# A state-space stage on eight NeuronCores: the convolution of the own half issued tap by tap, one more feed on ScalarE, the skip product earlier

## The chip, the cores and the metric

The kernel runs as one program on the 8 cores of one Trainium2 chip (two dies of four cores). The cores exchange nothing. The metric is the device time in microseconds (us) of the slowest core.

## The reference

The model takes x of 4 x 1024 x 128 in float32 and applies four layers, each on a layer norm of x and with a residual: a relu attention, a feed-forward layer with 8 routed experts and a shared one, a selective state space, and the same feed-forward layer again. The change touches only the third:

```python
x = resid * lax.rsqrt(jnp.mean(resid * resid, -1, keepdims=True) + EPS) * norm_w
skip = x @ skip_w.T
xe = x @ in_w.T                       # 256 channels
xc = causal depthwise convolution of xe over 4 tokens, + conv_b
xs = silu(xc)
delta = softplus(xs @ wd1.T @ wd2.T + wd2_b)
A = -exp(A_log)                       # 256 channels x 16 states
Bm, Cm = xs @ wb.T, xs @ wc.T         # 16 each
h = exp(delta * A) * h + (delta * xs) * Bm     # token by token
y = sum over the 16 states of h * Cm
y = (y + xs * W_D) * silu(skip)
return resid + y @ out_w.T
```

## The kernel before

Two cores share a batch element. Each produces 512 of its 1024 tokens, its own half (`own`, h = 1), and works through the other half (h = 0) only as far as it needs it: for the state at the border. The order of each engine's instructions is written out by hand, as a loop over 32 units with stages inserted at given indices. A unit is a pair of a half and one of the 16 states; units 0 to 15 are the other half, 16 to 31 the own half. Channels lie on partitions in two blocks (MT = 2), tokens along the free axis, so most instructions are 128 x 512 or 128 x 1024.

**Units of the other half.** ScalarE makes the decay of each block, the exponential of a suffix sum of delta (`decay`, L1391), in one of three PSUM banks psD. The feed, dx times the B row, is made by GpSimd with a row that SyncE loads broadcast from DRAM (L1181), or by VectorE with a row that TensorE spreads over the partitions into PSUM (L1501, then L1311; `FEED_ON_DVE` names these units). VectorE multiplies decay and feed and adds along the tokens (`shrink`, L1448), which gives the carry. A decay waits until the product three places before it has read its bank; a feed waits for the product four units back.

**Beside them,** the front part of the own half is computed: ScalarE normalises (L1078), TensorE turns (L1094), ScalarE writes xT (L1099), TensorE convolves (`convolve`, L1108: input projection and tap in one weight, four products of 128 x 128 by 512 tokens, accumulated in one bank for each channel block; block 0 when unit 0 is through, block 1 when unit 5 is, by `CONVOLVE_AT`), ScalarE applies Silu (L1113) between two activation table loads (L1410, L1413), TensorE lowers (L1119), ScalarE copies (`low_out`, L1124), SyncE stores the B and C rows (L1129) and reloads them one by one (L1135, L1340), TensorE raises z (L1140), ScalarE takes magnitude, exponential and logarithm (L1147, L1153, L1155), VectorE makes delta (L1161) and dx (`feed_own`, L1188). `AT_DECAY` gives the decay ahead of which ScalarE does each of its stages (two decays to a unit), `AT_UNIT` the unit for the others: on VectorE for `make_delta` and `feed_own`, on GpSimd for `residual` (L1082, L1364); `store` counts feeds on GpSimd. `WARM_OWN` is a number of bf16 products (L1551) whose result nobody reads, between the first two spreads and the third. `SPREAD_AT` says ahead of which stage of TensorE each spread for the other half goes.

**Units of the own half.** VectorE scans (L1462) decay and feed into one of four states. Feeds come from VectorE for units 16 and 18, from GpSimd for 17, and for the rest from ScalarE and TensorE: ScalarE scales the turned dx with a column of B, four instructions of 128 x 256 (L1400), two units ahead at most of what TensorE has turned back into the banks psF (`turn_feed`, L1544). The column of B and the turned dx are products of TensorE too (L1523, L1534), copied by ScalarE (L1422, L1427). GpSimd multiplies each state with the C row (`multiply_out`, L1329), and TensorE adds the parts up in psY (L1595), after it has started psY with the product with the diagonal of W_D (L1570). TensorE's loop over n sums part n and turns the feed of state n + 3 (`TURN_AHEAD`), block by block. Ahead of n = `SKIP_AT` it does the skip product (L1583), whose gate ScalarE makes after the last decay. At the end come the gate (L1489), the output product (L1605) and the residual sum (L1495).

Of the kernel before, what the change touches and what calls it, by code (L numbers as in the profile page):

```python
# [15 lines left out]
P = 128  # L16
TB = S // P
HALF = S // 2
# [10 lines left out]
ME, MN, MR, MC = 256, 16, 64, 4  # L29
MT = ME // P  # L30
# [938 lines left out]


SSM_RING, ROWS, PARTS_OUT, LAG = 4, 4, 3, 1
WARM_OWN = 4
BANKS = 3
PAD = 4
SOFT_STEPS = MT + 2
# [4 lines left out]
OWN = OWN_AT[0]  # L980


FEED_ON_DVE = {0, 1, 3, 7, 11} | {OWN + n for n in (0, 2)}
FEED_ON_ACT = {OWN + n for n in range(3, MN)}
FEED_BY = ["dve" if i in FEED_ON_DVE else "act" if i in FEED_ON_ACT else "pool" for i in range(len(UNITS))]
FEED_PLACE = [sum(FEED_BY[v] == FEED_BY[i] for v in range(i)) for i in range(len(UNITS))]
POOL_FEEDS, ACT_FEEDS = ([i for i in range(len(UNITS)) if FEED_BY[i] == by] for by in ("pool", "act"))
# [7 lines left out]

COLUMNS, DX_PARTS = 1, 2

FEEDS_AHEAD = {0: (0, 1), 1: (3,), 6: (7,), 9: (11,), 15: (16,)}
OUT_ON_DVE = MN - 1,

SKIP_AT = 10
OUT_ON_POOL = [n not in OUT_ON_DVE for n in range(MN)]
OUT_PLACE_POOL = [n for n in range(MN) if OUT_ON_POOL[n]]
OUT_PLACE = [sum(OUT_ON_POOL[v] == OUT_ON_POOL[n] for v in range(n)) for n in range(MN)]
# [2 lines left out]
EARLY_SPREADS = [i for i in range(OWN) if FEED_BY[i] == "dve"]  # L1007
OWN_SPREADS = [n for n in range(MN) if FEED_BY[OWN + n] == "dve"]

AT_DECAY = dict(normalise=3, xT_out=5, channels_out=15, low_out=16, magnitude=19, soften=21, columns=22, dx_out=34)  # L1010

SPREAD_AT = ("first", "first", "turn", "convolve") + ("last",) * (len(EARLY_SPREADS) - 4)

CONVOLVE_AT = 1, 6
AT_UNIT = dict(make_delta=14, feed_own=15, store=10, residual=18)


class StateSpace:
# [82 lines left out]
    def convolve(self, pe, h, e, psC):  # L1101

        pe.wait_ge(self.k.made_ready, MC)
        pe.wait_ge(self.xT_ready, h + 1)
        pe.wait_ge(self.halo_ready, h + 1)
        for t in range(MC):
            first = PAD + 1 - MC + t
            mm = pe.matmul(psC[:, :], self.k.conv_w[:, t, e * P:(e + 1) * P], self.xT[:, h, first:first + HALF], start=(t == 0), stop=(t == MC - 1))  # L1108
        mm.then_inc(self.conv_done, 1)

    def channels_out(self, act, h, e, psC):
        act.wait_ge(self.conv_done, h * MT + e + 1)
# [132 lines left out]
    def run(self):  # L1245
# [3 lines left out]
        with ExitStack() as ctx:  # L1249
# [10 lines left out]
            psT, psC, psL, psZ = psX[0], psX[1:3], psX[1], psX[2:4]  # L1260
# [11 lines left out]
            walked, carried, pool_out, dve_out, summed = sem("walked"), sem("carried"), sem("pool_out"), sem("dve_out"), sem("summed")  # L1272
            y_summed, y_ready, out_done, out_added = sem("y_summed"), sem("y_ready"), sem("out_done"), sem("out_added")
            block = ctx.enter_context(nc.Block())
            own = HALVES - 1
# [101 lines left out]
            def _(act):  # L1377
# [26 lines left out]
                for j in range(len(UNITS) * MT):  # L1404
                    if j == AT_DECAY["normalise"]:
                        self.normalise_own(act, own)
# [30 lines left out]
            def _(dve):  # L1437
# [33 lines left out]
                for i in range(len(UNITS)):  # L1471
                    if i == AT_UNIT["make_delta"]:
                        self.make_delta(dve, own, psZ)
                    if i == AT_UNIT["feed_own"]:
                        self.feed_own(dve)
                    for ahead in FEEDS_AHEAD.get(i, ()) if i < OWN else (i + 1,):
                        feed_unit(ahead)
# [20 lines left out]
            def _(pe):  # L1498
# [50 lines left out]
                early_spreads("first")  # L1549
                for _ in range(WARM_OWN):  # L1550
                    pe.matmul(psX[1][:, :], k.ident_b[:, :], k.spread[:, 0:HALF // P], start=True, stop=True)  # L1551
                early_spreads("turn")
                self.turn(pe, own, psT)
                early_spreads("convolve")
                for e in range(MT):

                    pe.wait_ge(walked, CONVOLVE_AT[e] * MT)
                    self.convolve(pe, own, e, psC[e])
                early_spreads("lower")
                self.lower(pe, own, psL)  # L1560
                early_spreads("raise_z")
# [12 lines left out]
                for n in range(MN):  # L1574
                    while q < len(OWN_SPREADS) and OWN_SPREADS[q] <= n + 2:
                        own_spread(q)
                        q += 1
                    if n == SKIP_AT:

# [7 lines left out]
                    for e in range(MT):  # L1587
# [7 lines left out]
                        mm = pe.matmul(psY[e][:, :], k.ident[:, :], part_place(n)[:, e], start=False, stop=(n == MN - 1))  # L1595
# [5 lines left out]
                for e in range(MT):  # L1601
                    pe.wait_ge(y_ready, e + 1)
                    for j in range(CT):
                        cols = slice(j * P, (j + 1) * P)
                        mm = pe.matmul(psOut[e][:, cols], y[:, e, cols], k.out_w[:, e], start=True, stop=True)  # L1605
# [134 lines left out]
```

## Time and profile before

| | us |
|---|---|
| median of 2 runs | 372.51 (368.09 and 376.93) |
| the profiled execution | 355.03 |
| its span on the slowest core (core 5) | 353.2 |
| spans of the eight cores | 346.5 to 353.2 |
| busy on core 5: TensorE, VectorE, ScalarE, GpSimd | 304.1, 233.7, 211.3, 149.1 |

All numbers of the trace are those of core 5. A duration is that of one instruction from start to end; instructions of one engine overlap at their ends, so the distance between two starts is shorter than a duration. Times of a row count from the start of the span. The difference between the profiled execution's time and its span, 1.8 us, lies outside the first and last instruction. The stage of the change goes from about 221 us to the second sum into x at 312 us; ahead of it are attention and the first feed-forward layer, behind it the second.

### The profile page before, as it was taken

What the parts mean: (1) busy time and instruction counts of PE and PEld (TensorE: products, weight loads), DVE (VectorE), ACT (ScalarE), POOL (GpSimd) and SP (SyncE); (2) the same over time, 40 slices, a digit from 0 to 9 for tenths busy, and PEclk for the clock granted to TensorE, in tenths of its full rate; (3) what the DMA queues carried; (4) which work ended last, traced back from release to release, by engine and by line L of the source; (5) the groups of instructions that cost most, each with busy time, mean ns of one, the idle gap of its engine ahead of it and who ended that gap; (6) DMA issues with size and microseconds to landing.
All of it is one profiled execution on the core that took longest, in us unless ns stands there. A gap on an engine that the chain in (4) does not pass through costs nothing. (4 is left out here: it accounts for less than half of the span.)

```text
span 353.2 us, 4805 instructions; the slowest of 8 cores (346.5 to 353.2 us)
## 1 busy us (share of the span) xinstructions
PE 304.1 (86%) x1563; PEld 148.8 (42%) x1563; DVE 233.7 (66%) x433; ACT 211.3 (60%) x319; POOL 149.1 (42%) x122
## 2 busy tenths in 40 slices
PE   7999948999989988798988994978637999988993
PEld 3523212223323422465765562334214565546671
DVE  4477644778757655379865138794997997866552
ACT  1466724766688789344444164698859999502651
POOL 3169600210013000075447122697759887510652
PEclk9999996999999999999999998699666999999998
DMA  5276575500000000000000004044502342000000
GB/s 134 62 209 177 187 223 176 158 0 2 0 2 0 2 1 3 0 3 0 0 3 0 0 26 102 12 96 109 149 0 59 108 104 89 2 0 1 2 0 30
DMA packets 16730, 19.68 MB, mean 56 GB/s; under 512 B 3521, under 2 KB 9218, under 8 KB 16706
## 3 DMA queue, kind: packets, MB, share of 16 engines
q1 hardware_dynamic: 15842, 18.71, 19.5%
q10 hardware_dynamic: 864, 0.66, 0.9%
q8 instruction: 13, 0.21, 0.3%
q14 instruction: 11, 0.09, 0.1%
HBM read 14.78 MB, written 4.59 MB: 55 GB/s over the span
## 5 line engine op out<-in xcount | busy, mean ns | idle before, releaser
L283 ACT ACTIVATE att_w<-att_scores 128x1024 f32<-128x1024 f32 x76 | 75.8, 1025 | 36.4 <-PE att_scores L444 36.1
L359 DVE TENSOR_SCALAR att_w<-att_scores 128x1024 f32<-128x1024 f32 x52 | 63.7, 1225 | 37.1 <-PE att_scores L444 36.7
L806 POOL TENSOR_TENSOR ffn_hidden_low<-ffn_hidden,ffn_hidden_high 128x512 fp32r<-128x512 f32 x30 | 38.4, 1288 | 86.9 <-ACT ffn_hidden_high L827 86.8
L458 PE MATMUL att_psO<-att_w,att_v_in 128*32 128x512 f32 x512 | 70.0, 620 | 4.3 <-ACT att_oT L290 2.1
L444 PE MATMUL att_scores<-att_q,att_k 32*128 32x512 f32 x256 | 39.0, 509 | 6.9 <-DMA att_q<-att_strips_q 5.5
L444 PEld LDWEIGHTS att_scores<-att_q,att_k 32*128 32x128 f32 x256 | 17.5, 186 | 61.9 <-issue 53.6
L1329 POOL TENSOR_TENSOR ssm_part<-ssm_state,ssm_c_all 128x1024 f32<-128x1024 f32 x15 | 35.4, 2364 | 7.3 <-DVE ssm_state L1462 7.3
L862 DVE TENSOR_TENSOR ffn_silu<-ffn_silu,ffn_psC 128x512 f32<-128x512 f32 x24 | 16.4, 685 | 25.4 <-PE ffn_psC L915 23.4
L820 ACT ACTIVATE ffn_silu<-ffn_psP 128x512 f32<-128x512 f32 x30 | 18.0, 600 | 24.3 <-PE ffn_psP L687 24.2
L1595 PE MATMUL ssm_psX<-ssm_part,ident 128*128 128x512 f32 x60 | 31.4, 620 | 0.0
L1181 POOL TENSOR_TENSOR ssm_feed<-ssm_dx,ssm_b_all 128x1024 f32<-128x1024 f32 x12 | 28.1, 2361 | 7.0 <-DVE ssm_feed L1448 4.7
L827 ACT CAST ffn_hidden_high<-ffn_hidden 128x512 fp32r<-128x512 f32 x30 | 18.6, 619 | 10.8 <-DVE ffn_hidden L867 9.9
L1391 ACT ACTIVATE ssm_psD<-ssm_suffix,neg_a 128x512 f32<-128x512 f32 x32 | 20.2, 677 | 5.7 <-PEq L739 3.3
L1448 DVE SCALAR_TENSOR_TENSOR ssm_feed<-ssm_psD,ssm_feed 128x512 f32<-128x512 f32 x32 | 20.3, 686 | 4.6 <-ACT ssm_psD L1391 4.5
L867 DVE TENSOR_TENSOR ffn_hidden<-ffn_silu,ffn_psG 128x512 f32<-128x512 f32 x30 | 20.5, 686 | 4.2 <-PE ffn_psG L687 3.4
L1544 PEld LDWEIGHTS ssm_psX<-ident,ssm_scaled 128*128 128x128 f32 x104 | 13.7, 148 | 21.1 <-issue 11.8
L1400 ACT ACTIVATE ssm_scaled<-ssm_dx_turned,ssm_b_columns 128x256 f32<-128x256 f32 x52 | 22.0, 493 | 0.1
L1544 PE MATMUL ssm_psX<-ident,ssm_scaled 128*128 128x128 f32 x104 | 16.4, 285 | 6.4 <-ACT ssm_scaled L1400 6.4
L458 PEld LDWEIGHTS att_psO<-att_w,att_v_in 128*32 128x32 f32 x512 | 10.7, 109 | 23.5 <-issue 16.5
L1462 DVE TENSOR_TENSOR_SCAN ssm_state<-ssm_suffix,ssm_carry,ssm_psX 128x512 f32<-128x512 f32 x14 | 17.8, 1277 | 2.1 <-PE ssm_psX L1544 1.7
L687 PE MATMUL ffn_psP<-ffn_xnT_high,w_high 128*128 128x512 f32 x30 | 15.4, 514 | 4.1 <-DVE ffn_hidden L867 2.8
L1462 DVE TENSOR_TENSOR_SCAN ssm_state<-ssm_dx,ssm_carry,ssm_psX 128x512 f32<-128x512 f32 x12 | 15.4, 1280 | 2.2 <-PE ssm_psX L1544 2.0
(245 smaller groups left out, 519.3 us busy)
## 6 DMA issues: line engine op xcount, KB each, us to landing
ssm_c_all<-bc_rows SPq DMA_DIRECT2D x16, 256.0 KB, 3.4
ssm_b_all<-bc_rows SPq DMA_DIRECT2D x12, 256.0 KB, 4.1
att_strips_k<-att_two_terms SPq DMA_DIRECT2D x8, 256.0 KB, 4.3
att_strips_q<-att_two_terms SPq DMA_DIRECT2D x8, 256.0 KB, 4.8
w<-in_fc SPq DMA_DIRECT2D x1, 1024.0 KB, 8.7
att_q<-att_strips_q SPq DMA_DIRECT2D x1, 1024.0 KB, 8.0
att_k<-att_strips_k SPq DMA_DIRECT2D x1, 768.0 KB, 7.3
x<-in_x SPq DMA_DIRECT2D x2, 256.0 KB, 4.6
```

Of the source, the lines that this page charges most:

```text
L283: act.activation(w[:, u % W_RING], scores[u % RING][:, :].rearrange("p (h q) -> p h q", h=2), ACT.Relu, scale=SCALE).then_inc(act_relu, 1)
L359: dve.tensor_scalar(w[:, u % W_RING], scores[u % RING][:, :].rearrange("p (h q) -> p h q", h=2), SCALE, 0.0, ALU.mult, ALU.max).then_inc(d ...
L444: mm = pe.matmul(scores[u % RING][:, j * HALF:(j + 1) * HALF], qk["k"][r, g, kt * P:(kt + 1) * P], qk["q"][r, g, halves[half]], start=True ...
L458: mm = pe.matmul(psO[j * STRIP:(j + 1) * STRIP, :], v_in[:, kt, (g * HG + j) * VW:(g * HG + j) * VW + STRIP], w[:, (2 * m + j // 2) % W_RI ...
L806: pool.tensor_tensor(hidden_low[:, n % RING_H], hidden[:, n % RING_H], hidden_high[:, n % RING_H].bitcast(F32), ALU.subtract).then_inc(low ...
L867: dve.tensor_tensor(hidden[:, n % RING_H], silu[:, s % 2], psG[s % 2][:, :], ALU.mult).then_inc(hidden_ready, 1)
L1181: pool.tensor_tensor(self.feed[:, i % SSM_RING], self.dx[:, :, cols], b, ALU.mult).then_inc(self.pool_feed, 1)
L1329: pool.tensor_tensor(part_place(n), state[:, OWN_AT[n] % SSM_RING], c, ALU.mult).then_inc(pool_out, 1)
L1400: ins = act.mul(scaled[:, place % 2, t], dx_turned[:, t], b_columns[:, t, n:n + 1])
L1462: dve.tensor_tensor_scan(state[:, i % SSM_RING, e], decay_place(i, e)[0], made, carry[:, n, e:e + 1], ALU.mult, ALU.add).then_inc(walked, 1)
L1544: mm = pe.transpose(psF[e][:, t * P:(t + 1) * P], scaled[:, place % 2, t, e * P:(e + 1) * P], k.ident[:, :])
L1595: mm = pe.matmul(psY[e][:, :], k.ident[:, :], part_place(n)[:, e], start=False, stop=(n == MN - 1))
```

## The change

The own convolution is issued tap by tap: each tap is two products, one for each channel block, and the taps wait until units 0, 2, 4 and 6 are through. Two banks are thus accumulated in turns. The warm-up products of `WARM_OWN` are dropped. In the other half VectorE feeds unit 2 in place of unit 3, one unit ahead, and unit 7 inside its own turn; the fifth spread goes ahead of `lower` in place of the end. In the own half unit 18 is fed by ScalarE and TensorE in place of VectorE, so that the first SBUF decay is that of unit 18. The skip product moves from the eleventh sum to the second. Several stages of ScalarE, VectorE and GpSimd change their index.

```diff
--- before.py
+++ after.py
@@ -969,7 +969,7 @@
 
 
 SSM_RING, ROWS, PARTS_OUT, LAG = 4, 4, 3, 1
-WARM_OWN = 4
+WARM_OWN = 0
 BANKS = 3
 PAD = 4
 SOFT_STEPS = MT + 2
@@ -980,8 +980,8 @@
 OWN = OWN_AT[0]
 
 
-FEED_ON_DVE = {0, 1, 3, 7, 11} | {OWN + n for n in (0, 2)}
-FEED_ON_ACT = {OWN + n for n in range(3, MN)}
+FEED_ON_DVE = {0, 1, 2, 7, 11, OWN}
+FEED_ON_ACT = {OWN + n for n in range(2, MN)}
 FEED_BY = ["dve" if i in FEED_ON_DVE else "act" if i in FEED_ON_ACT else "pool" for i in range(len(UNITS))]
 FEED_PLACE = [sum(FEED_BY[v] == FEED_BY[i] for v in range(i)) for i in range(len(UNITS))]
 POOL_FEEDS, ACT_FEEDS = ([i for i in range(len(UNITS)) if FEED_BY[i] == by] for by in ("pool", "act"))
@@ -995,10 +995,10 @@
 
 COLUMNS, DX_PARTS = 1, 2
 
-FEEDS_AHEAD = {0: (0, 1), 1: (3,), 6: (7,), 9: (11,), 15: (16,)}
+FEEDS_AHEAD = {0: (0, 1), 1: (2,), 7: (7,), 9: (11,), 15: (16,)}
 OUT_ON_DVE = MN - 1,
 
-SKIP_AT = 10
+SKIP_AT = 1
 OUT_ON_POOL = [n not in OUT_ON_DVE for n in range(MN)]
 OUT_PLACE_POOL = [n for n in range(MN) if OUT_ON_POOL[n]]
 OUT_PLACE = [sum(OUT_ON_POOL[v] == OUT_ON_POOL[n] for v in range(n)) for n in range(MN)]
@@ -1007,12 +1007,12 @@
 EARLY_SPREADS = [i for i in range(OWN) if FEED_BY[i] == "dve"]
 OWN_SPREADS = [n for n in range(MN) if FEED_BY[OWN + n] == "dve"]
 
-AT_DECAY = dict(normalise=3, xT_out=5, channels_out=15, low_out=16, magnitude=19, soften=21, columns=22, dx_out=34)
-
-SPREAD_AT = ("first", "first", "turn", "convolve") + ("last",) * (len(EARLY_SPREADS) - 4)
-
-CONVOLVE_AT = 1, 6
-AT_UNIT = dict(make_delta=14, feed_own=15, store=10, residual=18)
+AT_DECAY = dict(normalise=2, xT_out=3, channels_out=16, low_out=17, magnitude=20, soften=21, columns=26, dx_out=33)
+
+SPREAD_AT = ("first", "first", "turn", "convolve", "lower")
+
+CONVOLVE_AT = 1, 3, 5, 7
+AT_UNIT = dict(make_delta=11, feed_own=14, store=10, residual=21)
 
 
 class StateSpace:
@@ -1107,6 +1107,17 @@
             first = PAD + 1 - MC + t
             mm = pe.matmul(psC[:, :], self.k.conv_w[:, t, e * P:(e + 1) * P], self.xT[:, h, first:first + HALF], start=(t == 0), stop=(t == MC - 1))
         mm.then_inc(self.conv_done, 1)
+
+    def convolve_tap(self, pe, h, t, psC):
+
+        pe.wait_ge(self.k.made_ready, MC)
+        pe.wait_ge(self.xT_ready, h + 1)
+        pe.wait_ge(self.halo_ready, h + 1)
+        first = PAD + 1 - MC + t
+        for e in range(MT):
+            mm = pe.matmul(psC[e][:, :], self.k.conv_w[:, t, e * P:(e + 1) * P], self.xT[:, h, first:first + HALF], start=(t == 0), stop=(t == MC - 1))
+            if t == MC - 1:
+                mm.then_inc(self.conv_done, 1)
 
     def channels_out(self, act, h, e, psC):
         act.wait_ge(self.conv_done, h * MT + e + 1)
@@ -1552,10 +1563,10 @@
                 early_spreads("turn")
                 self.turn(pe, own, psT)
                 early_spreads("convolve")
-                for e in range(MT):
-
-                    pe.wait_ge(walked, CONVOLVE_AT[e] * MT)
-                    self.convolve(pe, own, e, psC[e])
+                for t in range(MC):
+
+                    pe.wait_ge(walked, CONVOLVE_AT[t] * MT)
+                    self.convolve_tap(pe, own, t, psC)
                 early_spreads("lower")
                 self.lower(pe, own, psL)
                 early_spreads("raise_z")
```

## Rows read from the trace of the kernel before

**Rows 1.** Timeline of VectorE: start, duration, instruction, count, in brackets idle time before.

```profile
228.25 1.22 DVE L1311 TENSOR_TENSOR ssm_feed<-ssm_dx,ssm_psX 128x1024 f32<-128x1024 f32 x1 [0.55 <-PE ssm_psX L1501]
229.38 0.68 DVE L1448 SCALAR_TENSOR_TENSOR ssm_feed<-ssm_psD,ssm_feed 128x512 f32<-128x512 f32 x1
...
229.99 0.69 DVE L1448 SCALAR_TENSOR_TENSOR ssm_feed<-ssm_psD,ssm_feed 128x512 f32<-128x512 f32 x1
...
242.09 0.69 DVE L1448 SCALAR_TENSOR_TENSOR ssm_feed<-ssm_psD,ssm_feed 128x512 f32<-128x512 f32 x1 [3.56 <-ACT ssm_psD L1391]
...
245.67 1.22 DVE L1311 TENSOR_TENSOR ssm_feed<-ssm_dx,ssm_psX 128x1024 f32<-128x1024 f32 x1 [1.10 <-PE ssm_psX L1501]
...
249.25 0.69 DVE L1448 SCALAR_TENSOR_TENSOR ssm_feed<-ssm_psD,ssm_feed 128x512 f32<-128x512 f32 x1 [0.53 <-ACT ssm_psD L1391]
...
257.46 1.22 DVE L1311 TENSOR_TENSOR ssm_feed<-ssm_dx,ssm_psX 128x1024 f32<-128x1024 f32 x1
...
259.99 2.46 DVE L1462 TENSOR_TENSOR_SCAN ssm_state<-ssm_psD,ssm_carry,ssm_feed 128x512 f32<-128x512 f32 x2
...
272.92 2.58 DVE L1462 TENSOR_TENSOR_SCAN ssm_state<-ssm_dx,ssm_carry,ssm_psX 128x512 f32<-128x512 f32 x2 [2.03 <-PE ssm_psX L1544]
...
297.99 2.58 DVE L1462 TENSOR_TENSOR_SCAN ssm_state<-ssm_suffix,ssm_carry,ssm_psX 128x512 f32<-128x512 f32 x2 [1.73 <-PE ssm_psX L1544]
```

**Rows 2.** Timeline of TensorE, same columns.

```profile
221.39 3.75 PE L1501 MATMUL ssm_psX<-low,ident 96*128 96x512 f32 x4 [2.23 <-PEq L739]
224.94 1.91 PE L1551 MATMUL ssm_psX<-spread,ident_b 128*128 128x512 bf16 x4
...
229.56 3.67 PE L1108 MATMUL ssm_psX<-ssm_xT,conv_w 128*128 128x512 f32 x8
235.63 3.70 PE L1108 MATMUL ssm_psX<-ssm_xT,conv_w 128*128 128x512 f32 x8 [2.40 <-DVE ssm_feed L1448]
...
249.50 3.75 PE L1570 MATMUL ssm_psX<-ssm_xs,w_d_diag 128*128 128x512 f32 x4 [2.28 <-ACT ssm_b_columns L1422]
...
267.22 1.97 PE L1544 MATMUL ssm_psX<-ident,ssm_scaled 128*128 128x128 f32 x8 [6.42 <-ACT ssm_scaled L1400]
...
302.44 0.60 PE L1544 MATMUL ssm_psX<-ident,ssm_scaled 128*128 128x128 f32 x4
```

**Rows 3.** Timeline of ScalarE, same columns.

```profile
230.17 6.20 ACT L1391 ACTIVATE ssm_psD<-ssm_suffix,neg_a 128x512 f32<-128x512 f32 x10 [0.87 <-DVE ssm_feed L1448]
236.39 1.28 ACT L1410 ACT_TABLE_LOAD   x1
...
239.37 0.69 ACT L1113 ACTIVATE ssm_xs<-ssm_psX,conv_b 128x512 f32<-128x512 f32 x1 [1.00 <-PE ssm_psX L1108]
...
242.00 0.57 ACT L1124 COPY low<-ssm_psX 96x512 f32<-96x512 f32 x1
...
246.50 1.05 ACT L1153 ACTIVATE ssm_soft<-ssm_soft 128x1024 f32<-128x1024 f32 x1
...
265.48 1.69 ACT L1400 ACTIVATE ssm_scaled<-ssm_dx_turned,ssm_b_columns 128x256 f32<-128x256 f32 x4
...
274.12 1.71 ACT L1400 ACTIVATE ssm_scaled<-ssm_dx_turned,ssm_b_columns 128x256 f32<-128x256 f32 x4
...
299.54 1.69 ACT L1400 ACTIVATE ssm_scaled<-ssm_dx_turned,ssm_b_columns 128x256 f32<-128x256 f32 x4
```

**Rows 4.** Timeline of GpSimd, same columns.

```profile
230.76 11.62 POOL L1181 TENSOR_TENSOR ssm_feed<-ssm_dx,ssm_b_all 128x1024 f32<-128x1024 f32 x5 [0.62 <-DVE ssm_feed L1448]
...
264.86 1.73 POOL L1082 TENSOR_SCALAR ssm_resid<-x,ssm_neg_mean,ssm_roots 128x128 f32<-128x128 f32 x4
266.67 1.27 POOL L1364 TENSOR_TENSOR x<-x,ssm_resid 128x512 f32<-128x512 f32 x1
```

**Rows 5.** TensorE by stretches of 1 us: length, busy, granted clock, DMA share, GB/s.

```profile
227.00:228.00 1.00, 1.00 (x3) 0.71 0.00 0
...
271.00:272.00 1.00, 1.00 (x2) 0.52 0.43 143
```

## The prediction

> **What bounds the kernel now.** I read the timelines of the engines from 212 to 330 us first, then the granted clock in stretches of 1 us. The stage that the change edits runs from about 221 to 311 us. Its first part (decays on ScalarE, scaled products on VectorE) is VectorE's: products follow each other every 0.61 us [rows 1], and what is lost are VectorE's idle times in brackets. The reader is to see four: 0.55 us at the third feed's spread, 3.56 us at 242.09 for a decay, 1.10 us for the spread of unit 11, 0.53 us at 249.25. The second is the large one. TensorE starts channel block 1 of the convolution only at 235.63, after 2.40 us of waiting for VectorE [rows 2]; so ScalarE's second Silu waits 1.00 us, and a decay comes behind two table loads of 1.28 us and two Silu [rows 3]. Then the own half of the sequence is scanned. From unit 20 (272.92) to unit 29 (297.99) a unit takes (25.07 - 1.73) / 9 = 2.59 us, and TensorE sets that: twice a unit it has four transposes (0.43 us) and a sum (0.87 us), with no gap. The losses there are 2.03 us at 272.92 and 1.73 us at 297.99, behind the skip product [rows 1]. ScalarE has 2.82 us of work a unit: (299.54 - 274.12) / 9 [rows 3]. It lives on a lead, and that will matter.
>
> **The four taps, and no warm-ups.** A: the warm-ups lie between spreads two and three [rows 2]. Without them the third spread runs at 224.94 and ends at 226.71 (1.77 us, half of 3.55, which is the distance of 221.39 and 224.94). Its feed starts at 228.25 - 0.55 = 227.70 and product 2 (I count products from 0) at 227.70 + 1.13 = 228.83. GpSimd starts with unit 3 now, and its row of five feeds moves with VectorE from 230.76 to about 230.2, 2.32 us each [rows 4]; unit 6 is then fed at 234.9, just when VectorE asks for it. I count nothing for it; what it comes late is lost again, up to 0.3 us.
> B: product 13 starts at 228.83 + 11 x 0.61 = 235.54, ends near 236.2 and releases the last tap. Four products took 3.55 us at the full clock (229.56 to about 233.1) [rows 2], so a tap of two takes 1.78 us, inside the 2.44 us of two units. Taps start near 228.6, 231.3, 233.8 and 236.3; the block ends are at 237.2 and 238.05 (before, 239.2). The number of products is the same, only their order is new, and no DMA is added.
> C: ScalarE ends decay 15 at about 236.45, loads Silu's table to 237.75, runs both Silu without the 1.00 us, and starts the second load at 239.05 instead of 240.07 [rows 3]. Decay 16 starts at 240.35, and low_out, which the lower product (spread 0.9 us and two products of 0.9 us after 238.05, so 240.8) just allows, at 240.97 instead of 242.00. Behind it: three decays (1.85 us), the two magnitudes, one decay; the exponential at 244.87 instead of 246.50. From there to product 21 it took 249.25 - 246.50 = 2.75 us, so product 21 starts at 247.6. That is 1.65 us early. VectorE's queue holds nothing else to do meanwhile: it idles 2.5 us from 238.6 (product 16 waits for decay 16), 0.5 us before product 17, and 1.75 us from 245.85. The large wait is cut up; it doesn't go. The spread of unit 11 now lies ahead of lower, which removes the 1.10 us. Store_bc follows low_out on SyncE's queue about 1 us earlier, and the b row behind it, which GpSimd wants for unit 15 near 251 us, has some 9 us from there.
> D: make_delta, feed_own and the copy of the columns only change their places. From product 21 to the first scan took 259.99 - 249.25 = 10.74 us with 0.19 us of idle. So the scan could start at 258.15. But the columns' copy now comes behind decay 25, which needs the bank of product 22: near 250.85, and TensorE's two products with the diagonal of W_D, which wait for it, start at 251.1 instead of 249.50. They take 3.55 us at the low clock, as there [rows 2]; they and the spread of unit 16 (0.9 to 1.8 us) end at 255.5 to 256.4, and VectorE wants the spread at 257.46 - 1.65 - 0.15 = 255.65. I take 0.35 us between the bounds 0 and 0.75. First scan: 258.5, 1.5 us early.
>
> **ScalarE feeds own unit 2, skip product second.** E: VectorE loses one feed (1.13 us) and ScalarE gains four scalings (1.6 us); TensorE swaps a spread for eight transposes, each 0.9 us at the full clock. Before, scalings for unit 19 began 5.49 us after the first scan [rows 1, 3]; now those for unit 18 wait for the first scan's first half only, so they begin at 258.5 + 2.0 and end at 262.2. The scan of unit 18 starts at 263.4. Scalings of unit 19 end 2.82 us later, at 265.05. From there TensorE has no gap: transposes, sum 0, transposes, sum 0, skip product. At the full clock this is 2 x 1.30 + 1.73 = 4.33 us, at the low clock twice that.
> F: the clock decides. TensorE was at 1.2 GHz from its start at 221.39 until about 227.6 (6.2 us), and from 267.22 until about 271.95 (4.7 us) [rows 2, 5]. I take 5.5 us: full clock from 270.55. 4.33 us of work from 265.05, half speed for 5.5 us, ends at 265.05 + 5.5 + (4.33 - 2.75) = 272.15. Bounds: 271.75 with 4.7 us, 272.5 with 6.2 us. So the transposes of unit 20 start where they did: 302.44 - 1.73 - 11 x 2.59 = 272.2 by the row of unit 31's [rows 2]. The early start pays for the skip product, and what is won is that it doesn't come at 295 us: 1.73 us.
> G: not all of this stays. Scalings of unit 22 wait for the transposes of unit 20: at 274.12, 1.92 us after them. From there ScalarE needs 9 x 2.82 + 1.69 = 27.1 us to the end of unit 31's scalings: 272.15 + 1.92 + 27.1 = 301.2. TensorE had its transposes of unit 31 at 302.44. So 1.2 us are left. ScalarE, not TensorE, is what ends last there, by half a us.
> H: residual (1.73 + 1.27 us on GpSimd [rows 4]) moves behind three multiplications. GpSimd has a product of 1,024 columns, 2.3 us by its feeds, for each unit of 2.6 us, and TensorE takes a part about 5 us after its scan; 3.0 us late is within the 2 us of the stalled scan of unit 20 and that distance. Nothing; without the stall, 0.5 us once.
> Sum: 0.55 + 1.1 us won by product 21 (it is then bound by ScalarE's order, C), 1.5 us at the first scan, 1.2 us at the end. The rest of the kernel is untouched. The profiled execution took 355.03 us (span 353.2), so it becomes 353.8. The median of the two runs shown is 17.5 us higher and they differ by 8.8 us; no view shows why. I carry the 1.2 us over: 371.3.
>
> **The clock once more.** The row at 227 us shows full clock only after six us of work, the warm-ups among it [rows 5]. By my times TensorE is busy without them too, from 221.39 to 230.3 without a gap, so the sum stays. The Trainium skill (TensorE: Matmul & The Clock Gate, section on the HAM clock gate) says that the array starts at half speed, rises after sustained work and falls when idle. By it the warm-ups are worth nothing here, but the gaps of 0.66 us between taps might drop the clock, and the sum would be that of the first rival. Against it, the 2.40 us gap at 235.63 left the clock up.
>
> **Rivals.**
> 1. Slower: TensorE drops to 1.2 GHz during the taps. A tap then takes 3.55 us, more than two units. Taps from 231.3: the last block ends at 241.95, the spread and lower at 247.3, z at 251.6, product 21 near 255.5 instead of 247.6; 7.9 us later than forecast. It decides from 1.2 us of delay at low_out on. Net 7.9 - 1.2 = 6.7 us slower: own time 361.7, median 379; if the clock comes back at the last tap, about half of the 7.9 us (median 375). For it: gaps at every tap. Against it: the gap of before was longer. Chance 0.08.
> 2. No gain: the clock rises a us later than I take, or the last lead of ScalarE is lost to a late spread or scaling. 0.5 us of clock costs 0.25 us; with a first scan at 259 us and 6.2 us of low clock the gain is under 0.6 us. Own time 354.7, median 372.2. For it: TensorE idles from 245 to 251 us. Chance 0.25.
> 3. More gain: full clock already at 268.5 us, 3.5 us after the start. Then 271.15 for unit 20 and 2.2 us gained: own time 352.8, median 370.3. For it: TensorE has eight transposes of unit 18 behind it, from 262.2 to 264.1. Against it: neither rise in the rows came so soon. Chance 0.2.
> 4. The reordering of the first part does nothing, since GpSimd's feeds or a new wait hold VectorE back to its old times: only the 1.73 us less ScalarE's 0.5 us remains, less 0.75 us for the later start. That is 0.5 us and can't be told from rival 2; it is in its chance.
>
> **Numbers.** Forecast (0.6 to 2 us gained) 0.45, rivals 0.08, 0.25, 0.2, others 0.02. About 2 per cent is what a measurement can tell from no change, and that is 7 us; only rival 1 comes near it. Own range of the forecast: 370.5 to 372. The range must hold both levels of time that are shown: 355.03 - 2.2 = 353 below, 372.51 + 3.5 = 376 above. Faster by over 2 per cent 0.06, within 0.90, slower 0.04.
>
> **What would show it.** Right: no warm-up products, four pairs of convolution products at 2.4 GHz ending near 238; second table load near 239; VectorE idle 2.5 us near 238.6 and 1.75 us near 245.9 (in place of 3.56, 1.10 and 0.53); first scan near 258.5; unit 20's scan near 272.9; no gap near 298; last transposes near 301.2 with ScalarE as the releaser. Wrong: a granted clock under 1 in the taps, a first scan not earlier than 259.5, or unit 20's transposes later than 273.4, which would leave nothing.

## The result, and the profile after

The changed kernel takes 353.73 us (median of 43 runs, 352.01 to 381.36). The kernel before, by now with 42 runs, takes 366.12 us (353.4 to 382.39). The ratio is 0.9969, 95% interval 0.9955 to 0.9984: 0.3 per cent faster, about 1.1 us. These medians can't be set against each other: in 25 of the 42 runs of before and 5 of the 43 after, the time was over 362 us, as in one where two cores of a die had a granted clock of 0.866 and 0.865, but in later series this was so in 1 of 79 runs of before, so their share is not the kernel's, and the ratio leaves such runs out. The profiled execution took 352.86 us (355.03 before), span 351.0 us, the slowest core now being core 4, cores from 347.4 to 351.0.

From here on times of the stage count from the start of VectorE's first spread feed, worked out for each core from its timeline (for core 4 below, 221.69 us is zero; before, on core 5, 223.54). What precedes differs by core and execution and is thereby left out. "Gate product" is the first product of the sum with the gate, the end of the scans.

| kernel (eight cores) | product 21 | first scan | scan of unit 20 | scan of unit 31 | gate product, median | gate product, latest core |
|---|---|---|---|---|---|---|
| before | 25.53 | 36.27 | 49.10 | 79.36 | 85.78 | 86.19 |
| after | 23.97 | 34.86 | 48.17 | 77.33 | 83.75 | 85.34 |

Timeline of VectorE after, core 4 (start, duration, instruction, count, in brackets idle time before and its releaser), to be read beside [rows 1]:

```profile
225.75 1.22 DVE L1322 TENSOR_TENSOR ssm_feed<-ssm_dx,ssm_psX 128x1024 f32<-128x1024 f32 x1
226.89 0.69 DVE L1459 SCALAR_TENSOR_TENSOR ssm_feed<-ssm_psD,ssm_feed 128x512 f32<-128x512 f32 x1
...
239.24 0.69 DVE L1459 SCALAR_TENSOR_TENSOR ssm_feed<-ssm_psD,ssm_feed 128x512 f32<-128x512 f32 x1 [2.45 <-ACT ssm_psD L1402]
240.26 0.69 DVE L1459 SCALAR_TENSOR_TENSOR ssm_feed<-ssm_psD,ssm_feed 128x512 f32<-128x512 f32 x1 [0.33 <-ACT ssm_psD L1402]
...
240.88 1.22 DVE L1322 TENSOR_TENSOR ssm_feed<-ssm_dx,ssm_psX 128x1024 f32<-128x1024 f32 x1
...
245.71 0.69 DVE L1459 SCALAR_TENSOR_TENSOR ssm_feed<-ssm_psD,ssm_feed 128x512 f32<-128x512 f32 x1 [1.78 <-ACT ssm_psD L1402]
...
256.86 4.81 DVE L1473 TENSOR_TENSOR_SCAN ssm_state<-ssm_psD,ssm_carry,ssm_feed 128x512 f32<-128x512 f32 x4
...
267.22 1.28 DVE L1473 TENSOR_TENSOR_SCAN ssm_state<-ssm_dx,ssm_carry,ssm_psX 128x512 f32<-128x512 f32 x1 [1.28 <-PE ssm_psX L1555]
271.43 2.58 DVE L1473 TENSOR_TENSOR_SCAN ssm_state<-ssm_suffix,ssm_carry,ssm_psX 128x512 f32<-128x512 f32 x2 [2.93 <-POOL ssm_part L1340]
...
294.96 2.58 DVE L1473 TENSOR_TENSOR_SCAN ssm_state<-ssm_dx,ssm_carry,ssm_psX 128x512 f32<-128x512 f32 x2 [0.20 <-PE ssm_psX L1555]
```

The waits of 0.55, 3.56, 1.10 and 0.53 us have become 2.45, 0.33 and 1.78 us. The 1.73 us near unit 29 are gone, and from 294.96 on small gaps of 0.20 to 0.25 us appear instead: TensorE waits there for ScalarE. The releaser of the 2.93 us at 271.43 is misleading: TensorE turned the feed of unit 20 at 270.69, behind two sums and the skip product.

Timeline of TensorE after, core 4, beside [rows 2]:

```profile
219.53 5.51 PE L1512 MATMUL ssm_psX<-low,ident 96*128 96x512 f32 x6 [1.93 <-PEq L739]
...
231.91 1.99 PE L1118 MATMUL ssm_psX<-ssm_xT,conv_w 128*128 128x512 f32 x4 [0.43 <-DVE ssm_feed L1459]
234.36 1.98 PE L1118 MATMUL ssm_psX<-ssm_xT,conv_w 128*128 128x512 f32 x4 [0.47 <-DVE ssm_feed L1459]
...
249.29 3.43 PE L1581 MATMUL ssm_psX<-ssm_xs,w_d_diag 128*128 128x512 f32 x4 [5.85 <-ACT ssm_b_columns L1433]
...
260.61 1.97 PE L1555 MATMUL ssm_psX<-ident,ssm_scaled 128*128 128x128 f32 x8 [6.15 <-ACT ssm_scaled L1411]
263.43 1.12 PE L1555 MATMUL ssm_psX<-ident,ssm_scaled 128*128 128x128 f32 x4 [0.86 <-ACT ssm_scaled L1411]
...
268.61 2.25 PE L1594 MATMUL ssm_psD<-ssm_xT,skip_w 128*128 128x512 f32 x4
270.69 0.60 PE L1555 MATMUL ssm_psX<-ident,ssm_scaled 128*128 128x128 f32 x4
```

Timeline of ScalarE after, core 4, beside [rows 3], and the granted clock (third number) by stretches of 1 us:

```profile
234.57 1.28 ACT L1421 ACT_TABLE_LOAD   x1
235.86 1.27 ACT L1124 ACTIVATE ssm_xs<-ssm_psX,conv_b 128x512 f32<-128x512 f32 x2
237.15 1.28 ACT L1424 ACT_TABLE_LOAD   x1
...
242.96 1.05 ACT L1164 ACTIVATE ssm_soft<-ssm_soft 128x1024 f32<-128x1024 f32 x1
...
258.86 1.69 ACT L1411 ACTIVATE ssm_scaled<-ssm_dx_turned,ssm_b_columns 128x256 f32<-128x256 f32 x4
```

```profile
258.00:259.00 1.00, 0.00 (x0) 1.00 0.00 0
259.00:260.00 1.00, 0.00 (x0) 0.54 0.00 0
...
268.00:269.00 1.00, 1.00 (x2) 0.50 0.52 72
269.00:270.00 1.00, 1.00 (x3) 0.84 0.57 55
```

Both Silu run without a gap (1.27 us for two). The clock of this core falls to 1.2 GHz at 259 us, while TensorE idles, and is back only at 269.3, 8.7 us after TensorE took up the feeds. On the other seven cores it is back 5.9 to 6.3 us after that point, and their gate products lie at 83.21 to 83.83 us, that of core 4 at 85.34. At the gate product 2.0 us are won on the median core, and 0.85 us on the latest (86.19 - 85.34).

Why is the time only 1.1 us shorter? A part of the win is lost behind the gate product, where the two kernels do the same work. From there to the last instruction it took 43.63 to 43.66 us on every core before, and takes 44.44 to 44.49 us on seven cores after (44.00 on core 4). Two places make the difference. These are the instructions on core 5 before (gate product at 309.60 us):

```profile
324.25 0.68 DVE L867 TENSOR_TENSOR ffn_hidden<-ffn_silu,ffn_psG 128x512 f32<-128x512 f32 x1
...
349.13 0.66 PE L933 MATMUL ffn_psY<-ident,ffn_oT 128*128 128x128 f32 x4 [0.68 <-ACT ffn_oT L839]
```

and on core 0 after (gate product at 302.96 us):

```profile
317.95 0.69 DVE L867 TENSOR_TENSOR ffn_hidden<-ffn_silu,ffn_psG 128x512 f32<-128x512 f32 x1 [0.26 <-issue]
...
342.86 1.11 PE L933 MATMUL ffn_psY<-ident,ffn_oT 128*128 128x128 f32 x4 [0.68 <-ACT ffn_oT L839]
```

VectorE starts the first one 14.99 instead of 14.65 us behind the gate product, on all eight cores. It stands 0.26 us for nothing that the trace shows; the cause stays open. And the last four transposes take 1.11 instead of 0.66 us on the seven cores, since the clock falls to 1.2 GHz 39.4 to 39.6 us behind the gate product, just ahead of them (granted clock 0.50 from 343 to 344 us on core 0). Before, it fell at 40.3 to 40.9 us, behind them. So 2.0 us won on the median core and 0.8 us lost behind leave 1.2 us, about the measured 1.1.

The spans on record say the same: in the 39 executions after that the ratio keeps, the median core takes 349.5 us and the slowest 351.7 us on average; in 78 executions of before in the later series it was 350.7 and 352.3 us.

### The profile page after: what moved, and what is told of

It is laid out like the page before. It is cut to its first block and busy times, and to the rows that moved or that the text cites. A ratio compares the mean times of both kernels' runs of the same rounds, so it can differ in the third digit from the quotient of the medians.

```text
span 351.0 us, 4811 instructions; the slowest of 8 cores (347.4 to 351.0 us)
## 1 busy us (share of the span) xinstructions
PE 304.1 (87%) x1558; PEld 149.9 (43%) x1565; DVE 233.1 (66%) x432; ACT 212.7 (61%) x323; POOL 149.4 (43%) x122
## 5 line engine op out<-in xcount | busy, mean ns | idle before, releaser
L444 PEld LDWEIGHTS att_scores<-att_q,att_k 32*128 32x128 f32 x256 | 17.6, 184 | 59.8 <-issue 53.5
L1411 ACT ACTIVATE ssm_scaled<-ssm_dx_turned,ssm_b_columns 128x256 f32<-128x256 f32 x56 | 23.8, 504 | 2.4 <-PE ssm_psX L1555 2.4
L1555 PE MATMUL ssm_psX<-ident,ssm_scaled 128*128 128x128 f32 x112 | 18.7, 296 | 7.0 <-ACT ssm_scaled L1411 7.0
L1555 PEld LDWEIGHTS ssm_psX<-ident,ssm_scaled 128*128 128x128 f32 x112 | 14.9, 153 | 22.4 <-ACT ssm_scaled L1411 11.2
L1473 DVE TENSOR_TENSOR_SCAN ssm_state<-ssm_dx,ssm_carry,ssm_psX 128x512 f32<-128x512 f32 x14 | 17.9, 1279 | 2.3 <-PE ssm_psX L1555 1.7
```

What stands on the lines that cost most here:

```text
L444: mm = pe.matmul(scores[u % RING][:, j * HALF:(j + 1) * HALF], qk["k"][r, g, kt * P:(kt + 1) * P], qk["q"][r, g, halves[half]], start=True ...
L1411: ins = act.mul(scaled[:, place % 2, t], dx_turned[:, t], b_columns[:, t, n:n + 1])
L1473: dve.tensor_tensor_scan(state[:, i % SSM_RING, e], decay_place(i, e)[0], made, carry[:, n, e:e + 1], ALU.mult, ALU.add).then_inc(walked, 1)
L1555: mm = pe.transpose(psF[e][:, t * P:(t + 1) * P], scaled[:, place % 2, t, e * P:(e + 1) * P], k.ident[:, :])
```

## The experiments

All start from the changed kernel but the last. Ratios are against the kernel before.

| run | product 21 | first scan | scan of unit 20 | scan of unit 31 | gate, median | gate, latest | ratio (interval) |
|---|---|---|---|---|---|---|---|
| skip_late | 24.01 | 34.92 | 46.58 | 77.30 | 83.72 | 84.87 | 0.9955 (0.9941 to 0.9969) |
| unit18_on_vector | 24.01 | 34.99 | 50.02 | 79.18 | 85.60 | 85.84 | 0.9978 (0.9964 to 0.9991) |
| filled_gap | 23.97 | 34.86 | 47.44 | 77.05 | 83.47 | 83.90 | 0.9943 (0.9926 to 0.9959) |
| conv_in_blocks | 25.15 | 36.59 | 50.27 | 79.43 | 85.85 | 87.05 | 1.0023 (1.0009 to 1.0037) |
| blocks_filled | 24.45 | 35.14 | 48.39 | 77.55 | 83.97 | 85.80 | 0.9986 (0.9972 to 0.9999) |
| warm_back | 24.41 | 35.84 | 49.75 | 78.91 | 85.33 | 85.94 | 0.9995 (0.9982 to 1.0009) |
| gaps_filled | 24.01 | 34.44 | 46.12 | 75.68 | 82.10 | 82.43 | 0.9891 (0.9866 to 0.9916) |
| gaps_unit24 | 24.01 | 34.45 | 46.12 | 83.34 | 89.75 | 91.62 | 1.012 (1.0101 to 1.014) |
| gaps_unit24_early | 24.01 | 34.45 | 46.12 | 77.38 | 83.80 | 85.51 | 0.9974 (0.9957 to 0.9991) |
| short_scaling | 23.97 | 34.89 | 48.25 | 76.79 | 83.22 | 84.62 | 0.9945 (0.9928 to 0.9962) |
| gaps_short_scaling | 24.01 | 34.44 | 46.12 | 74.88 | 81.30 | 81.83 | 0.9856 (0.9837 to 0.9875) |
| before_filled | 25.74 | 36.48 | 48.77 | 79.42 | 85.84 | 86.86 | 0.9986 (0.9967 to 1.0005) |

The gate columns come from one profile of each kernel, the ratio from more executions. 86.19 less the latest gate product, set against 354 us times one less the ratio, gives 1.3 and 1.6 us (skip_late), -0.9 and -0.8 (conv_in_blocks), 3.8 and 3.9 (gaps_filled), but also -5.4 and -4.2 (gaps_unit24) and -0.7 and 0.5 (before_filled). The median core, from the mark to its last instruction, comes as close: off by 0.4 us on average, as the latest gate product is, and by 1.0 us at most. Which of the two sets the time is not settled, and a difference well under 1 us in one of these columns says little of the time.

**The skip product back at the eleventh sum.**

```diff
-SKIP_AT = 1
+SKIP_AT = 10
```

> The changed kernel with one part undone: the skip product back at the eleventh sum. All times count from VectorE's first spread feed of the stage, median of the eight cores (changed kernel: scan of unit 20 at 48.2 us, scan of unit 31 at 77.3 us, gate product at 83.8 us). Theory of the prediction (its point G: after unit 20 ScalarE, not TensorE, ends last): without the skip product in front of it the scan of unit 20 comes 1.7 to 2.5 us earlier, ScalarE's scalings follow from there, and TensorE's 1.7 us of skip product fall partly into the lead that it then has; the scan of unit 31 comes 0.5 to 1 us earlier than in the changed kernel, so the move as such costs a little. Rival (the move is what wins the time): a new stall of 1.7 us near unit 29 and the scan of unit 31 up to 1.7 us later.

Unit 20 is 1.6 us earlier, just short of the expected 1.7 to 2.5, and the end is level (83.72 against 83.75): neither the theory's 0.5 to 1 us nor the rival's loss. VectorE on core 0:

```profile
275.24 1.28 DVE L1473 TENSOR_TENSOR_SCAN ssm_state<-ssm_dx,ssm_carry,ssm_psX 128x512 f32<-128x512 f32 x1
277.02 1.28 DVE L1473 TENSOR_TENSOR_SCAN ssm_state<-ssm_dx,ssm_carry,ssm_psX 128x512 f32<-128x512 f32 x1 [0.50 <-PE ssm_psX L1555]
...
293.01 2.58 DVE L1473 TENSOR_TENSOR_SCAN ssm_state<-ssm_dx,ssm_carry,ssm_psX 128x512 f32<-128x512 f32 x2 [1.73 <-PE ssm_psX L1555]
```

From unit 20 to 31 it takes 30.72 us: 28.55 us of TensorE's work, 1.73 us of skip product, and 0.44 us, nearly the 0.50 us at 277.02. There TensorE waits 0.21 us for a part that GpSimd makes late, behind the residual. So the moved skip product wins nothing by itself on the median core. The two times can't be told apart (0.9941 to 0.9969 here, 0.9955 to 0.9984 for the changed kernel).

**Unit 18 fed by VectorE.**

```diff
-FEED_ON_DVE = {0, 1, 2, 7, 11, OWN}
-FEED_ON_ACT = {OWN + n for n in range(2, MN)}
+FEED_ON_DVE = {0, 1, 2, 7, 11, OWN, OWN + 2}
+FEED_ON_ACT = {OWN + n for n in range(3, MN)}
```

> The changed kernel with the feed of unit 18 back on VectorE. Theory: the first scalings wait for the second scan again and come about 2.5 us later after the first scan; TensorE starts its gapless work with the same 4.3 us ahead of unit 20, so the scan of unit 20 and all behind it come 1.5 to 2 us later (scan of unit 20 near 50, gate product near 85.5 us, level with the kernel before). Rival: only VectorE's own 1.13 us of feed count, because ScalarE's pace of 2.82 us a unit sets the end in both; then the gate product is within 1.1 us of the changed kernel's 83.8.

In the stage the theory holds: unit 20 comes 1.85 us later, the gate product too (85.60). This edit is what brings TensorE's work forward. In time little of it is seen: 0.3 us, less than the two intervals can tell apart. A part comes back behind the gate product. VectorE's wait there (14.99 against 14.65 us) is missing in this kernel, as in all those in which VectorE feeds a second own unit, and present in all others; and the last transposes take 0.66 us on five cores here, on one in the changed kernel. Also, the 1.85 us are those of one profile each.

**TensorE's idle time filled.** First one gap, then three:

```diff
                 turn_dx()
+                pe.wait_ge(dve_feed, len(EARLY_SPREADS) + len(OWN_SPREADS))
+                for _ in range(22):
+                    pe.matmul(psB[:, :], k.ident_b[:, :], k.spread[:, 0:HALF // P], start=True, stop=True)
```

> The changed kernel with 22 bf16 products of 128 x 128 by 512 whose result nobody reads, placed on TensorE between the turning of dx and the first scaled feed, where it idles 4.5 to 6 us. Theory (point F: the clock decides when unit 20 can be turned): the granted clock stays at 2.4 GHz, the sums and the skip product take half as long, the scan of unit 20 comes at 46.5 to 47 us instead of 48.2, and the cores become alike; then ScalarE bounds the rest, so the gate product comes 1 to 1.5 us earlier on the median core and up to 2.8 us on the latest; time 0.3 to 0.8 per cent under the changed kernel's. Rival (TensorE's order and ScalarE's start bound it, not the clock): less than 0.3 us at the scan of unit 20 and no change of time.

```diff
                 columns()
+                fill(len(EARLY_SPREADS), 22)       # wait for so many feeds, then 22 such products
...
                 turn_dx()
+                fill(len(EARLY_SPREADS) + 1, 22)
...
                             turn_feed(ACT_FEEDS[0], e)
+                        fill(len(EARLY_SPREADS) + 1, 6)
```

> The changed kernel with products that nobody reads in three idle times of TensorE: 22 behind the columns, 22 behind the turning of dx, 6 behind the first scaled feed. In filled_gap four of eight cores kept 2.4 GHz (scan of unit 20 at 46.3 us) and three lost it in the third gap (48.2). Theory: now all cores keep it: scan of unit 20 at 46.0 to 46.5 us on every core, none at 35.7 us for the first scan, gate product near 82.2 us on all cores, time 0.9 to 1.2 per cent under that of the kernel before. Rival (late cores are late for another reason): the spread between cores stays at 1.5 us or more.

With one gap filled three cores have unit 20 at 46.3 to 46.4 us and three at 48.2 to 48.3; the last two keep the clock too, but have their first scan late (35.7 us) and unit 20 at 47.4. On core 0, one of the late ones, the clock fell at 264 us, in the next gap, in which TensorE waits for the second scaled feed:

```profile
262.00:263.00 1.00, 0.22 (x3) 1.00 0.00 0
263.00:264.00 1.00, 0.05 (x1) 1.00 0.51 119
264.00:265.00 1.00, 1.00 (x5) 0.50 0.58 141
```

With all three filled unit 20 is at 46.1 us on seven cores (46.85 on one), the first scan at 34.4 on all, and the gate product at 82.06 to 82.43. TensorE on core 1:

```profile
251.31 1.96 PE L1587 MATMUL ssm_psX<-ssm_xs,w_d_diag 128*128 128x512 f32 x4 [1.09 <-ACT ssm_b_columns L1433]
...
261.92 1.09 PE L1555 MATMUL ssm_psX<-ident,ssm_scaled 128*128 128x128 f32 x8
262.85 1.46 PE L1561 MATMUL ssm_psX<-spread,ident_b 128*128 128x512 bf16 x6
...
267.39 1.88 PE L1601 MATMUL ssm_psD<-ssm_xT,skip_w 128*128 128x512 f32 x4
```

The products with the diagonal take 1.96 instead of 3.43 us, the eight transposes 1.09 instead of 1.97. The clock, which the forecast took as a lump of 5.5 us, is a cost of its own that differs by core, and most of the spread between cores is due to it. Ratio 0.9891: 3.9 us under the kernel before, the fastest kernel of the study that computes everything.

**The convolution in blocks, and the same with its gap filled.**

```diff
-CONVOLVE_AT = 1, 3, 5, 7
+CONVOLVE_AT = 1, 6
...
-                for t in range(MC):
-                    pe.wait_ge(walked, CONVOLVE_AT[t] * MT)
-                    self.convolve_tap(pe, own, t, psC)
+                for e in range(MT):
+                    pe.wait_ge(walked, CONVOLVE_AT[e] * MT)
+                    self.convolve(pe, own, e, psC[e])
+                    if e == 0:
+                        fill(0, 7, psT)            # blocks_filled alone
```

> The changed kernel with the convolution issued block by block again (block 0 after unit 0, block 1 after unit 5), all else as changed. Theory: in the changed order of the units the last tap ends only about 0.5 us before a block would, so ScalarE's second Silu and all behind it come 0.2 to 0.7 us later and product 21 at 24.2 to 24.7 us instead of 24.0: the taps are worth little, the moved feeds and indices more. Rival (the taps themselves win the time that product 21 came earlier, 1.5 us): product 21 at 25.3 us or later.

> The convolution block by block, as in the run before (conv_in_blocks), with 7 bf16 products that nobody reads in the gap between the blocks. Theory: of what the blocks lost, 0.5 us is their later end on every core and the rest (1.4 us on four of eight cores) is the granted clock, which fell in the gap between the blocks or behind it. With the gap filled product 21 comes at 24.4 to 24.5 us on all cores and none shows 25.8; gate product 84.0 to 84.4 us, time within 0.3 per cent of the changed kernel's. Rival (blocks lose by their order, not by the clock): four cores still near 25.8 us.

In blocks, four cores have product 21 at 24.45 us, as the theory said, and four at 25.8 to 26.2, the rival's value. TensorE on core 0, one of those, and the clock:

```profile
229.29 5.40 PE L1108 MATMUL ssm_psX<-ssm_xT,conv_w 128*128 128x512 f32 x8 [1.97 <-DVE ssm_feed L1459]
```

```profile
228.00:229.00 1.00, 0.00 (x0) 1.00 0.38 37
229.00:230.00 1.00, 0.71 (x2) 1.00 1.08 150
230.00:231.00 1.00, 1.00 (x3) 0.86 0.91 137
231.00:232.00 1.00, 1.00 (x2) 0.50 0.98 154
```

The second block starts behind 1.97 us of idle time, the clock falls in the middle of it, and the block takes 5.40 instead of 3.70 us. With 7 products that nobody reads in the gap all eight cores have product 21 at 24.45 or 24.46 us. So the taps are worth 0.48 us by their order, on every core, and 1.4 to 1.7 us more on cores where the gap between blocks lets the clock fall. In time it is 0.5 per cent (1.0023 against 0.9969): with the convolution in blocks the rest of the change is a loss.

**The warm-ups back.**

```diff
-WARM_OWN = 0
+WARM_OWN = 4
```

> The changed kernel with the four warm-up products back between the second and the third spread. Theory (step A): they only stand in the way of the third spread, so the third feed comes 0.55 us later and everything behind it follows: product 21 at 24.5 us instead of 24.0, gate product 0.3 to 0.6 us later. Rival (they help the clock up): first convolution products faster and product 21 level with the changed kernel's 24.0 or earlier.

Product 21 comes 0.44 us later (24.41; the theory had 0.5), but the gate product 1.6 us later instead of 0.3 to 0.6, and the time is that of the kernel before. On core 0 product 21 is level (24.04), and yet the first scan is 1.3 us late (35.75 against 34.48). TensorE there:

```profile
246.95 3.75 PE L1581 MATMUL ssm_psX<-ssm_xs,w_d_diag 128*128 128x512 f32 x4 [5.85 <-ACT ssm_b_columns L1433]
250.50 1.91 PE L1512 MATMUL ssm_psX<-low,ident 96*128 96x512 f32 x2
```

The spread of unit 16 runs at 1.2 GHz; in the changed kernel's core 0 it took 1.02 us. Six of eight cores have their first scan at 35.7 to 36.3 this way, and none in the changed kernel's profile. But that profile is a lucky one. In the four kernels that are the same as it up to the first scan (skip_late, unit18_on_vector, filled_gap, short_scaling) 10 of 32 cores have it at 35.7 to 35.8: on core 1 of skip_late the spread takes 1.91 us and VectorE waits 1.18 us for it. So late spreads make the loss at the first scan, and a part of the 1.6 us is chance; whether the warm-ups, 25 us earlier, make them more frequent is not shown.

**ScalarE relieved.** Twice with the feed of unit 24 on VectorE, the spread for it at sum 6 and then at sum 4, and then with two of its four scalings left out:

```diff
-FEED_ON_DVE = {0, 1, 2, 7, 11, OWN}
-FEED_ON_ACT = {OWN + n for n in range(2, MN)}
+FEED_ON_DVE = {0, 1, 2, 7, 11, OWN, OWN + 8}
+FEED_ON_ACT = {OWN + n for n in range(2, MN) if n != 8}
...
-                    while q < len(OWN_SPREADS) and OWN_SPREADS[q] <= n + 2:
+                    while q < len(OWN_SPREADS) and OWN_SPREADS[q] <= n + 4:     # gaps_unit24_early alone
...
-                    for t in range(CT):
+                    for t in range(2 if i == OWN + 8 else CT):                  # the two of short_scaling
```

> As gaps_filled, and the feed of unit 24 on VectorE instead of ScalarE and TensorE. Theory (point G, ScalarE is the bound once the clock is not): ScalarE saves 1.6 us once, TensorE is the bound again at 2.59 us a unit, gate product 0.5 to 0.9 us earlier than in gaps_filled. Rival (ScalarE does not bind there): no gain, or VectorE's 1.13 us come on top.

> As gaps_unit24, with the spread of unit 24 issued two sums earlier on TensorE (ahead of sum 4 instead of sum 6). In gaps_unit24 VectorE stood 4.75 us before that feed, since the spread lay behind sums whose parts GpSimd had not made. Theory: that stall goes, ScalarE has 1.6 us less to do, and the gate product comes 0.5 to 1 us earlier than the 82.1 us of gaps_filled; time 0.1 to 0.3 per cent lower. Rival (ScalarE does not bind there, or VectorE's feed delays the scans by its 1.13 us): 82.1 us or later.

> The changed kernel with two of the four scalings of unit 24 left out (the feed of unit 24 is wrong for half of the tokens): ScalarE has 0.8 us less to do once, in the middle of the scans, and nothing else changes. Theory (point G: ScalarE is what ends last after unit 20, by about 0.6 us over TensorE): from the scan of unit 20 to that of unit 31 it takes 28.5 to 28.6 us instead of 29.16, TensorE then being the bound, and the gate product comes 0.6 us earlier after the scan of unit 20. Rival (TensorE binds throughout): 29.16 us unchanged.

> gaps_filled with the same two scalings of unit 24 left out (the feed of unit 24 is wrong for half of the tokens). Theory: there ScalarE binds all the way from its first scaling (29.56 us from the scan of unit 20 to that of unit 31, TensorE alone 28.55), so the whole 0.8 us show: 28.75 us, gate product near 81.3 us. Rival: 29.56 and 82.1 us unchanged.

Both kernels with unit 24 on VectorE miss. VectorE in gaps_unit24, core 5, and in gaps_unit24_early, core 2:

```profile
280.59 1.22 DVE L1322 TENSOR_TENSOR ssm_feed<-ssm_dx,ssm_psX 128x1024 f32<-128x1024 f32 x1 [4.75 <-PE ssm_psX L1512]
281.73 2.45 DVE L1473 TENSOR_TENSOR_SCAN ssm_state<-ssm_dx,ssm_carry,ssm_psX 128x512 f32<-128x512 f32 x2
284.09 4.49 DVE L1473 TENSOR_TENSOR_SCAN ssm_state<-ssm_suffix,ssm_carry,ssm_feed 128x512 f32<-128x512 f32 x2
```

```profile
276.92 1.22 DVE L1322 TENSOR_TENSOR ssm_feed<-ssm_dx,ssm_psX 128x1024 f32<-128x1024 f32 x1 [0.44 <-PE ssm_psX L1512]
278.06 2.45 DVE L1473 TENSOR_TENSOR_SCAN ssm_state<-ssm_dx,ssm_carry,ssm_psX 128x512 f32<-128x512 f32 x2
280.42 4.49 DVE L1473 TENSOR_TENSOR_SCAN ssm_state<-ssm_suffix,ssm_carry,ssm_feed 128x512 f32<-128x512 f32 x2
```

The earlier spread takes the stall away (4.75 to 0.44 us). What is left is the scan of unit 24, which has decay and feed both in SBUF and takes 4.49 us for the pair instead of 2.45 to 2.58: 1.26 us for the first block and 3.32 us for the second. With the feed's 1.13 us that is more than ScalarE saves: from the scan of unit 20 to that of unit 31 five cores take 31.26 us instead of 29.56, and three some 32.95, which is not explained. So this test couldn't tell whether ScalarE binds. The short scalings could: from the scan of unit 20 to that of unit 31 the changed kernel takes 29.16 us and short_scaling 28.54 (expected 28.5 to 28.6); gaps_filled takes 29.56 and gaps_short_scaling 28.76 (expected 28.75). ScalarE is the last bound in both kernels, by 0.6 us in the changed one.

**The kernel before, filled.** Its edit puts 8 such products behind the columns and 12 in the gap ahead of the first scaled feed:

```diff
                 columns()
+                fill(len(EARLY_SPREADS), 8)
...
                     if n == 0:
+                        pe.wait_ge(own_ready, COLUMNS + DX_PARTS)
+                        fill(len(EARLY_SPREADS), 12, psF[0])
```

> The kernel before the change with products that nobody reads in two idle times of TensorE: 8 behind the columns, 12 between the copy of the turned dx and the first scaled feed (unit 19). If the clock is a cost that both kernels share, the scan of unit 20 comes 1.5 to 2.4 us earlier than the 49.1 us of before and ScalarE's pace leaves 1 to 1.5 us of it: gate product near 84.5 us instead of 85.8, still 2 us behind gaps_filled (82.1). Rival (filling does all and the change nothing): gate product near 82.5 us.

Neither outcome. TensorE on core 0:

```profile
260.07 3.05 PE L1550 MATMUL ssm_psX<-spread,ident_b 128*128 128x512 bf16 x12
266.17 1.10 PE L1544 MATMUL ssm_psX<-ident,ssm_scaled 128*128 128x128 f32 x8 [3.04 <-ACT ssm_scaled L1400]
267.10 3.19 PE L1603 MATMUL ssm_psX<-ssm_part,ident 128*128 128x512 f32 x4
```

The products ended too soon: 3.04 us of idle time were left, and the sums behind it ran at 1.2 GHz again (3.19 us for two, 1.73 at the full clock). What a kept clock would give the kernel before stays open.

## Why the prediction was right or wrong

**The level of the time failed.** The step was "I carry the 1.2 us over: 371.3". Two runs, 368.09 and 376.93 us, were taken for the kernel's level; over 42 runs the median of before is 366.12 us, and that of the change 353.73, 17.6 us under the 371.3 and outside the forecast's own 370.5 to 372. The profiled execution's own time was the sound base: 353.8 us was said for it, 352.86 was measured. The size of the change was 0.3 per cent in the forecast and in the ratio, but by luck, as the last paragraph shows.

**A to C held, and D in its number.** Third feed without its wait (0.55 us); product 16 after 2.45 us of waiting and product 21 after 1.78 (said 2.5 and 1.75); product 21 1.56 us early on the median core (said 1.65); Silu without a gap; first scan at 34.86 (said 258.5 - 223.54 = 34.96). D's 0.35 us was to be a wait for the spread of unit 16. Three cores wait 0.18 to 0.36 us for it; on three others the product that makes dx takes 1.72 to 2.00 instead of 1.29 us, which D had as unchanged. And D's upper bound of 0.75 us is too low: in the profiles of other kernels that are the same up to there a core waits 1.18 us. What B did not see is why the taps matter: it gave them no price of their own, and rival 1 feared the clock in the gaps of 0.66 us. The gaps between taps are 0.41 to 0.89 us on the eight cores, and the clock stays once it is up; behind the block order's gap of 2.0 to 2.6 us it falls on four of eight cores. The warm-ups did do something, where the prediction had them worth nothing: in the three kernels with them the clock is at 2.4 GHz 2.4 to 4.1 us after the mark on all 24 cores, in the changed kernel on three cores only after 6.6 to 6.7 us. Product 21 doesn't feel it (23.96 to 24.03 us on all eight).

**E held.** The scan of unit 18 came at 39.8 (said 263.4 - 223.54 = 39.9), and undone it costs 1.85 us at unit 20, but hardly any time.

**F failed in its size and in its last sentence.** Reckoned from the second scaled feed as F does, the clock was back after 3.0 to 3.5 us on seven cores and 5.9 on the eighth, not after 5.5. So the scan of unit 20 came 0.9 us early on the median core, where F had it level; those seven cores are rival 3, with 2.0 us at the gate product, and core 4 is near the forecast. And "what is won is that it doesn't come at 295 us: 1.73 us" is wrong as a cause: with the skip product late again the median end is the same. Its place decides only where the 1.73 us are paid.

**G held:** ScalarE ends last by 0.6 us (said half a us), shown by the two short scalings.

**H held in effect.** GpSimd waits 2.27 us for TensorE's sums on core 4 before the residual comes, which H did not see, and nothing waits for it. Without the stall of unit 20 the residual costs the 0.5 us that H gave.

**The sum failed in a term put at nothing, and its size held by luck.** The step is "The rest of the kernel is untouched." The instructions behind the stage are the same, but they take 0.8 us longer on seven cores: 0.34 us in VectorE's wait and 0.45 us in transposes at 1.2 GHz. The stage itself won 0.8 us more on the median core than the 1.2 us said, by F's error. The two cancel. The sum was also made as if all cores were like core 5.

## What to carry to other kernels

Where several cores run alone and the slowest counts, read a change's stage on all of them, and from a mark inside the stage. Then read on to the last instruction, for a shorter stage shifts what stands behind it against the clock, and unchanged instructions can take longer. One profile shows each core once, and its luck with the clock; look at other kernels that are the same up to that point. Look at TensorE's granted clock behind each of its waits: a stage that seems bound by an order of products may be bound by the clock that it starts with, and issuing the same products evenly, or filling a gap up to the next real product, can be worth more than the order. When one bound is moved, look for the engine that had a lead, for it ends last next.

## What the runs showed of the hardware

- 50 products of TensorE in its idle times, whose result nobody reads, made the kernel 0.8 per cent faster (ratio 0.9891 against 0.9969). The Trainium skill (TensorE: Matmul & The Clock Gate, section on the HAM clock gate) has the array fall to half speed when idle; the trace agrees (1.00 to 0.54 at 259 us). In conv_in_blocks the clock fell behind gaps of 1.97 to 2.61 us on four cores (product 21 at 25.8 to 26.2 us) and stayed behind gaps of 1.68 to 2.84 us on the other four (24.45 us), so the length of a gap alone doesn't tell.
- Of two scans of 128 x 512 with decay and feed in SBUF the first, which started 0.17 us ahead of a product of GpSimd, took 1.26 us; the second, beside the product, took 3.32 us and ended 1.08 us behind it. GpSimd's product took 3.25 us. With the feed in PSUM the scans took 1.25 to 1.28 us and the product beside them 2.36. That the two engines hold each other up is the likely reading; no run leaves one of them out. GpSimd on core 2 of gaps_unit24_early:

```profile
274.76 4.69 POOL L1340 TENSOR_TENSOR ssm_part<-ssm_state,ssm_c_all 128x1024 f32<-128x1024 f32 x2
280.59 3.25 POOL L1340 TENSOR_TENSOR ssm_part<-ssm_state,ssm_c_all 128x1024 f32<-128x1024 f32 x1 [1.14 <-DVE ssm_state L1473]
```
